# Transposes of the identity in TensorE's waits outside the loop, and delta's bias products ahead of the norm's transposes

### What is the reference?

```python
x = x + attention(layernorm(x))      # 16 heads of 8, rotary, softmax
x = x + experts(layernorm(x))        # 8 experts of width 256, the best 2 of each token
x = x + state_space(layernorm(x))    # below
x = x + experts(layernorm(x))        # the same weights

def state_space(h):                  # inner width 256, 16 states
    x, z = split(h @ W_in.T)
    dt_low, B0, C0 = split(x @ W_x.T)
    delta = softplus(dt_low @ W_dt.T + b_dt)
    def fp_step(y):
        x_tilde = (x - y) @ W_mix.T + y
        Bt, Ct = normalize(B0 + shift(y) @ W_b.T), normalize(C0 + shift(y) @ W_c.T)
        # h_t = exp(delta * A) * h_(t-1) + delta * x_tilde * Bt;  y_t = h_t . Ct + D * x_tilde
        return layer_norm(selective_scan(x_tilde, delta, A, Bt, Ct, D))
    y = 0
    for _ in range(8):
        y = y + 0.99 * (fp_step(y) - y)
    y = fp_step(y)
    return (silu(z + shift(y) @ W_zy.T) * y) @ W_out.T
```

### What was edited?

A helper transposes the 128 x 128 identity n times into the first 128 columns of one PSUM bank that nothing reads at that time. The program calls it at nine places, all outside the loop, with 9, 12, 16, 4, 4, 32, 8, 16 and 4 transposes; the two calls of `ssm_inputs` with 4 lie in the same wait, and the 16 of the mixture run twice a sequence. In `ssm_inputs` the bias products move ahead of the norm's transposes, behind a wait for the expert sum that last read one of their banks.

```diff
--- before.py
+++ after.py
@@ -443,6 +443,11 @@
 
         @block.tensor
         def _(eng):
+            def keep_busy(n, to):
+
+                for _ in range(n):
+                    eng.transpose(ps[:, to, 0:P], ident[:], ident[:])
+
             def turn_norm(at, n, dst):
 
                 for tb in range(TB):
@@ -535,7 +540,9 @@
                         mm = eng.transpose(blocks(7)[:, tb, :], oT[:, tb * P:(tb + 1) * P], ident[:])
                     mm.then_inc(o_turned.sem, o_turned.up(at))
 
+                keep_busy(9, 0)
                 turn_head(0)
+                keep_busy(12, 0)
                 turn_head(1)
                 for h in range(NH + AHEAD + 2):
                     behind = h - AHEAD
@@ -563,6 +570,7 @@
                 mm.then_inc(projected.sem, projected.up(at))
 
             def mixture(at, coming=None):
+                keep_busy(16, 1)
                 turn_norm(at, n_moe, blocks(4))
                 eng.wait_ge(experts_loaded, 16 * 3)
                 eng.wait_ge(n_moe.xnT.sem, n_moe.xnT.count(at, 1))
@@ -618,10 +626,13 @@
                         start(coming, PE_START.index(e))
 
             def ssm_inputs(at):
-                turn_norm(at, n_ssm, blocks(4))
+                keep_busy(4, 1)
+                eng.wait_ge(summed.sem, summed.count(at, NE - 1))
                 for tb in range(TB):
                     eng.matmul(wide[:, tb, :], one[0:1, 0:1].broadcast_to([1, P]), b_dt[:],
                                start=(tb % 2 == 0), stop=False)
+                keep_busy(4, 1)
+                turn_norm(at, n_ssm, blocks(4))
                 eng.wait_ge(n_ssm.xnT.sem, n_ssm.xnT.count(at, 1))
                 for tb in range(TB):
                     mm = eng.matmul(wide[:, tb, :], xnT[:, tb * P:(tb + 1) * P], x_dt[:],
@@ -636,6 +647,7 @@
                                     xnT[:, tb * P:(tb + 1) * P], x_mix[:],
                                     start=(tb % HB == 0), stop=(tb % HB == HB - 1))
                 mm.then_inc(xmix_done.sem, xmix_done.up(at))
+                keep_busy(32, 3)
 
                 eng.wait_ge(x_mixed_a.sem, x_mixed_a.count(at, 1))
                 eng.wait_ge(dl_ready.sem, dl_ready.count(at, 1))
@@ -671,6 +683,8 @@
                     elif p == 2:
                         eng.wait_ge(c_copied.sem, c_copied.count(at, 1))
                     scan_input(at, m, j, FIRST_BANK[p])
+                    if p == 2:
+                        keep_busy(8, 3)
                     if p in FIRST_REP_AT:
                         cb = NK + FIRST_REP_AT.index(p)
                         eng.wait_ge(da_ready.sem, da_ready.count(at, NM * (cb // 2 - 1)))
```

### Where does the old version spend its time?

One profiled execution on the slowest core, in us unless ns is written; L12 is line 12 of the kernel. 1 busy time (PEld: TensorE's weight loads), 2 busy tenths in 40 slices (PEclk: granted clock), 3 DMA queues, 4 the chain that ended last, 5 costly groups with the idle time before them and its releaser, 6 DMA issues.

```text
span 10628.6 us, 254158 instructions
## 1 busy us (share of the span) xinstructions
PE 9367.1 (88%) x86042; PEld 6259.7 (59%) x86042; DVE 9021.3 (85%) x16781; ACT 7321.0 (69%) x15068; POOL 6111.1 (57%) x4900
## 2 busy tenths in 40 slices
PE   7988889888898888988889888898888988889888
PEld 4656656566565665656656566565665656656566
DVE  6978979788797887978879798797987979879798
ACT  5867768677685776857767576675766857668576
POOL 1936728367293672926729277292762927639276
PEclk9999999999999999999999999999999999999999
DMA  0000000000000000000000000000000000000000
GB/s 21 0 3 1 1 3 0 3 1 1 3 0 3 1 2 3 0 3 1 2 3 0 3 1 1 3 0 3 1 1 3 0 3 1 2 3 0 3 1 3
DMA packets 648462, 23.40 MB, mean 2 GB/s; under 512 B 629185, under 2 KB 647250, under 8 KB 647506
## 3 DMA queue, kind: packets, MB, share of 16 engines
q1 hardware_dynamic: 647890, 16.11, 3.6%
HBM read 9.40 MB, written 4.19 MB: 1 GB/s over the span
## 4 chain that ended last, share of the span: by engine, by line
DVE 31%; PE 27%; issue 17%; POOL 15%; ACT 5%; DVEq 2%; DMA 1%; POOLq 1%; SPq 0%; ACTq 0%
DVE work L1563 15%; POOL work L1662 15%; DVE work L1553 6%; PE ps L579 4%; PE ps L584 4%; PE ps L594 3%; PE ps L527 2%; PE ps L515 2%; PE ps L788 1%; ACT da L945 1%; DMA hend<-work 1%; PE ps L492 1%; PE ps L654 1%; DVE stats L1185 1%; DVEq L1547 1%
## 5 line engine op out<-in xcount | busy, mean ns | idle before, releaser
L1662 POOL TENSOR_TENSOR work<-work,crep 128x512 f32<-128x512 f32 x4608 | 5767.5, 1275 | 4437.9 <-DVE work L1502 3820.5
L1061 ACT ACTIVATE scan_in<-du,bcn 128x256 f32<-128x256 f32 x8832 | 3685.7, 497 | 18.1 <-PE ps L788 13.6
L1563 DVE TENSOR_TENSOR_SCAN work<-da,hend,ps 128x256 f32<-128x256 f32 x4608 | 3037.4, 724 | 45.1 <-PE ps L788 22.3
L788 PE MATMUL ps<-w_ident,scan_in 128*128 128x128 f32 x18432 | 2722.0, 282 | 325.4 <-ACT scan_in L1061 111.3
L788 PEld LDWEIGHTS ps<-w_ident,scan_in 128*128 128x128 f32 x18432 | 2034.1, 143 | 1286.9 <-issue 724.3
L1553 DVE TENSOR_TENSOR_SCAN work<-da,ps 128x512 f32<-128x512 f32 x2048 | 2364.1, 1200 | 19.1 <-PE ps L788 2.4
L778 PE MATMUL ps<-work,w_sel 128*32 128x256 f32 x17792 | 1410.2, 393 | 157.0 <-POOL work L1662 146.2
L979 ACT ACTIVATE work<-ps,w_gate_b 128x512 f32<-128x512 f32 x512 | 351.8, 687 | 895.2 <-PE ps L579 894.7
L1292 DVE TENSOR_REDUCE smax<-ps 128x1 f32<-128x512 f32 x1024 | 661.1, 686 | 201.5 <-PE ps L492 197.5
L778 PEld LDWEIGHTS ps<-work,w_sel 128*32 128x32 f32 x17792 | 355.5, 108 | 619.3 <-POOL work L1662 370.3
L945 ACT ACTIVATE da<-ps 128x512 f32<-128x512 f32 x1024 | 572.9, 596 | 164.1 <-PE ps L515 157.4
(11 more groups left out here) (201 smaller groups left out, 12259.1 us busy)
## 6 DMA issues: line engine op xcount, KB each, us to landing
hend<-work SPq DMA_DIRECT2D x2304, 1.0 KB, 1.8
x_in<-in_x SPq DMA_DIRECT2D x17, 256.0 KB, 2.8
out<-work SPq DMA_DIRECT2D x16, 256.0 KB
gate_w<-in_gate_w SPq DMA_DIRECT2D x1, 1024.0 KB, 5.4
up_w<-in_up_w SPq DMA_DIRECT2D x1, 1024.0 KB, 7.5
down_w<-in_down_w SPq DMA_DIRECT2D x1, 1024.0 KB, 9.4
w_w_zy<-in_w_zy SPq DMA_DIRECT2D x1, 256.0 KB
work<-in_w_mix SPq DMA_DIRECT2D x1, 256.0 KB
```

The lines of the kernel that those rows point to most:

```text
L788: mm = eng.transpose(ps[:, bank, c:c + P], scan_in[:, m, tb, 2 * j + s].rearrange("p k c -> p (k c)"), ident[:])
L1061: ins = eng.activation(scan_in[:, m, tb, :, k, :], du[:, hf, tb, :].rearrange("p (e c) -> p e c", c=GC), ACT.Copy, scale=bcn[:, hf, tb, 0, ...
L1563: ins = eng.tensor_tensor_scan(hst[:, p % NHID, half], da[:, 1, 2 * p + s, :], ps[:, RING[p % 4], half], hend[:, 2 * p + s:2 * p + s + 1], ...
L1662: eng.tensor_tensor(prod[:, to, :].rearrange("p (s t) -> p s t", s=2), hst[:, p % NHID, :].rearrange("p (s t) -> p s t", s=2), crep[:, hf, ...
```

### How fast was the old version?

| what | before |
|---|---|
| time, median of 3 runs | 10606.17 us (10604.21 to 10610.16) |
| the profiled execution's own time | 10630.49 us |
| its span | 10628.6 us, granted TensorE clock 0.958 in the mean |
| busy share | PE 88%, VectorE 85%, ScalarE 69%, GpSimd 57% |
| one sequence, by the distance of the same step in two sequences (701.85 and 1364.37 us) | 662.5 us |
| chain that ended last | VectorE 31%, PE 27%, issue 17%, GpSimd 15% |
| eight matmul records of 256 columns (L836) at 1283.06 us, granted clock 1.00 | 1.89 us |
| the same eight at 1298.52 us, granted clock 0.50 | 3.78 us |

### Faster or slower?

The kernel now needs 1.1% less time.

| | before | changed |
|---|---|---|
| median of the timed runs | 10605.19 us (10599.39 to 10610.16) | 10487.27 us (10469.80 to 10497.72) |
| ratio to before | | 0.9887, 95% interval 0.9871 to 0.9903 |
| the profiled execution's own time | 10630.49 us | 10469.80 us |
| its mean granted TensorE clock | 0.958 | 0.980 |
| time at granted clock 0.50, by sequence (clock records of the trace, summed and divided by 16) | 55.8 us | 26.0 us |

The kernel became faster by 118 us, 7.4 us a sequence. The forecast was 203 us and 12.7 us a sequence: 10405 us, range 10350 to 10480. The changed kernel's profiled execution is the fastest of its four and that of before lies 25 us above its median, so their difference, 161 us, is larger than the timed one.

What follows compares the result with a forecast made beforehand. TensorE, slowed to half clock after waits outside the loop, was taken to bound the changed stages. Terms 6.5 + 2.2 + 2.6 + 1.4 = 12.7 us per sequence, times 16 is 203 us off: 10405 us, range 10350 to 10480.

Steps and rivals of the forecast that it cites:

- The added transposes of the identity hold the clock: Waits outside the loop: filled with transposes (0.15 us each), they keep TensorE's clock full, so products behind avoid half speed.
- The terms of the mixtures and of the output stage: Two mixtures: 1.3 us each, 2.6 together; behind the loop, gate's products and four transposes: 2.2 us less per sequence.
- The clock at delta's products: State-space input: delta's products run at full clock behind the filled wait and take 1.9 us less.
- The earlier start: State-space input: bias products moved into the norm's 3.47 us wait let delta's products start 3.4 us earlier.
- The start of attention: Attention's first turns and scores ran at half clock; full clock estimated to save 1.4 us, added transposes fitting the wait.

### Why the forecast had the right sign and too large a size

**The main cause of the gain.** The kernel gained 1.1% (118 us, forecast 203) because TensorE spends 26.0 instead of 55.8 us of each sequence at the 1.2 GHz level, and because delta's bias products left the path: delta's products start 5.30 instead of 7.76 us behind the last expert product. With the move alone the kernel took 10560 us, 44 us below before; with the transposes alone 10508 us, 96 us below; with both 10487 us, 118 us below.

**The added transposes of the identity hold the clock: right.** Behind the long waits that they fill, the products took their full-clock time in the second sequence: the repeats of delta over the partitions 1.95 instead of 3.64 us, the gate's products 1.99 instead of 3.78, the router 1.03 instead of 1.85. The Trainium skill (TensorE: Matmul & The Clock Gate, section "What's actually happening") says that the clock follows how busy the engine has been recently. The trace agrees: behind 32 transposes of no use the stretch of delta's repeats had 1.00 (840 to 844 us), and before the change, behind an idle wait, 0.50 (856 to 860 us).

**The terms of the mixtures and of the output stage: right.** The two mixtures were forecast 2.6 us a sequence shorter and the stage behind the last scan 2.2; it was 2.7 and 2.0 us. The two had been worked out from the durations of the same instructions at both clock levels, cut where another engine's chain (the routing on VectorE) holds the next step.

**The clock at delta's products: this step failed.** The forecast took 5.3 us off at the state-space input, 3.4 for the earlier start and 1.9 because delta's products would run at full clock. They got 2.5 and 0.4 us. In the second sequence they still took 3.33 us, behind two unfilled waits of 0.53 us (for the norm) and 0.69 us (for ScalarE's copy of its transposes). The clock fell 0.5 us into delta's products. It did so just behind these waits in 11 of 16 sequences, and in the other five near the first of them. With eight more transposes in the two waits they took 2.25 us in the mean and the kernel 10443 us, 44 us below the changed one. The sum that took the wait for filled left this out: its parts, 0.6 + 1.9 + 0.6 = 3.1 us, ran as priced (825.95 to 829.05 us) but fell short of the 3.47 us wait, and the 0.69 us wait behind it wasn't in the sum at all. In longer fills the price was wrong too. A transpose was priced at 0.15 us from a group of four that took 0.60; in a row of 32 it takes 3.66 / 32 = 0.11 us. So 16 of them took 1.91 instead of 2.4 us and left 1.28 us idle in front of the mixture's norm. There the clock also fell, in 25 of 32 mixtures, but mostly 0.7 to 2.0 us behind the router's start, and the mixtures' term came out as forecast all the same.

**The earlier start: mis-sized.** It was forecast at 3.4 us and came to 2.5. I read it from one sequence, in which delta's products came 8.35 us behind the last expert product. That is the largest distance of the 16 sequences, which only three of them have: the range is 7.46 to 8.35 us and the mean 7.76, since in the others part of the bias products ran at full clock (3.0 to 3.4 us instead of 3.78). The changed kernel needs 5.30 us in the mean, and 5.25 in that sequence. So even there it is 3.1 us and not 3.4: the move also bared the 0.69 us wait for ScalarE's copy of the norm, which the bias products used to cover.

**The start of attention: forecast 1.4 us off, measured 0.2 us on. This step failed too.** The forecast let nine transposes fit into the wait there at no cost. The wait was taken for a wait for VectorE, as the profile names it. But TensorE also has to go around the loop's edge, and nothing behind the edge can start sooner: the nine transposes began 1.6 to 2.3 us behind the last product, when VectorE's copy was nearly done (1.9 us), and pushed attention's first transposes, its first turn, from 2.2 to 3.2 us. In 6 of 15 sequences the clock fell in the nine transposes themselves. The full clock gave 0.8 us back. Without the nine the first turn was at 2.2 us again. Placed ahead of the edge they ran at once, but the edge's pause of 1.6 us then followed them. Neither version differs from the changed kernel in its time (ratios to before of 0.9880 both, against 0.9887), so the cost of the nine is read from the traces alone.

**What the half clock is worth.** With the transposes alone, 26 us less of it brought 6.0 us a sequence (96 us in 16 sequences). Products at half clock cost time only where something waits for TensorE's end. From the end of delta's products to the first repeat there is a chain of VectorE and ScalarE. It takes 8.4 us before, in the changed kernel, and with delta's products at full clock.

**What stays open.** The stretch with the loop, which isn't touched, took 390.0 us in the trace of before and 388.5 us in that of the changed kernel; by sequence it varies from 387.3 to 394.6 us in all traces. Executions of one kernel differ by 9 to 41 us, so steps of under 15 us can't be seen in the times. That the loop's variation makes this difference isn't shown, since each kernel has one trace, and whether it has to do with the clock at the loop's entry wasn't tried.

### What carries over to other kernels?

Idle stretches of TensorE can be filled with work of no use to keep its clock, and independent products should go there first: they take the same place and leave the path as well. Count what is left idle after the fill from durations of back-to-back instructions, over every short wait up to the first product that has to be fast, and look at several repetitions of a stage before reading a term from one. Look also at what the moved work used to cover. A fill behind a loop's edge starts only when the engine is around it, so look for "issue" time or for a releaser that had long been done before putting one there.

### What did the runs show that was not expected?

- The pause of TensorE at the edge of the outer loop, which runs once a sequence, is 1.6 to 2.3 us from its last matmul to the first one behind the edge, even when that waits for nothing (1.85 us in the second sequence). With the nine transposes placed ahead of the edge it came behind them (1.6 to 2.2 us), so it isn't covered by matmuls still in the queue. The Trainium skill (Advanced Engine Details and Errata, section "Control Flow Timing") gives about 51 ns for a branch and 108 ns for one with a comparison. The measured pause is over ten times that, so it has another part. The traces show a candidate. At every edge a transfer of 16 KB of instructions on DMA queue q8 begins 0.2 to 1.1 us before TensorE's last matmul ends, and TensorE's first matmul behind the edge starts 1.5 to 2.0 us after it has landed, in all seven traces. The later it lands, the longer the pause (correlation 0.93 to 0.97 in each trace), and with the nine transposes ahead of the edge it begins 0.9 us later behind the last expert product, about as much as they take. The records don't say whose instructions these are, and no run changed the transfer, so this is a reading and not shown.
- A transpose of 128 x 128 in float32 takes 0.11 us in a row of 32 and 0.23 us in a row of 12 at half clock (2.77 / 12).
- The clock fell behind two idle stretches of only 0.53 and 0.69 us at the end of a mostly filled wait (in 11 of 16 sequences; in the other five already near the first of them). With both filled to less than 0.3 us, delta's products took their full-clock 1.99 us in 11 of 16 sequences, and in none of 16 before.
